# A four-layer graph network: node sums in one PSUM bank at register addresses, one wide comparison for four, another order of attention's steps

## The chip, the cores and the metric
One core of one Trainium2 chip runs the whole kernel as one launch. The metric is the device time in microseconds (us). The engines are TensorE (PE, matrix products), VectorE (DVE), ScalarE (ACT), GpSimd (POOL) and SyncE (SP); each runs its own stream in order, and they meet at semaphores. POOL issues the indirect DMAs (gathers and scatters of rows by an index list), SP the others.

## The reference
There are 3125 nodes of 256 channels and 50000 edges (src, dst). Each of four layers does x = x + gnn(norm(x)) + mix(norm(x)), then x = x + ffn(norm(x)).
- Layer 0: two edge sums with edge weights (segment_sum(val * h[col], row)), linear attention with elu features, and experts, 2 of 8.
- Layer 1: an edge sum, attention without features, and experts, 1 of 32 (argmax).
- Layer 2: a segment_max over edges, slice attention and a feed-forward part, and experts, 2 of 4, whose scores come from graph attention (GAT) over a second edge list of 32768 edges and loops:

```python
e = leaky_relu(a_src[src] + a_dst[dst], negative_slope=0.2)
ee = exp(e - e_max[dst])
denom = segment_sum(ee, dst, num_segments=M)
agg = segment_sum(h[src] * (ee / (denom[dst] + 1e-16))[:, :, None], dst, num_segments=M)
```
- Layer 3: two hypergraph convolutions (four edge sums), linear attention, and experts, 2 of 8.

## The kernel before
The nodes are 25 tiles (NT) of 125 (TP). EdgeGroups sorts each edge list into tiles of 128 edges that all belong to one tile of nodes (a group); records hold index and node within the group, and edge_group the group's number of every edge tile.

**run_slots** (L41) writes each engine's stream: a list of phases (lag, function), run slot by slot in the order of the list, phase by phase, a phase with lag 2 working on the piece two slots back. The loop is unrolled by 4 or 8 pieces. So the list is the order of an engine's work, written by hand. **reuse** (L530) is the wait that frees a buffer.

**GroupNumbers** (L63) gives an engine the group numbers of a batch in registers. At every second batch its sequencer runs a TENSOR_LOAD and register operations for two batches (2K values), all under line L74; it is done for a slot where batch and lag add up to an even number.

**sum_edges** (L419) runs six times with K = 4 edge tiles a batch and 104 batches. POOL gathers four tiles of rows (L462); in layer 0 ACT scales them (L476); DVE's choose makes the one-hot matrices, four comparisons of the column number with the records (L511); PE multiplies them with the rows (L495, 128x256, with 512 in layer 0); DVE's collect (lag 1) adds the four sums to the groups' places in SBUF (L521). Beside the passes of layer 3 run parts of its attention. **max_edges** (L1973) is the like for layer 2, with gathers (L2024) and a wide comparison for a batch (L2125).

**gat_sums** (L2408) has K = 5 and 56 batches and works on chip alone. DVE chooses (L2495, one wide comparison), ACT casts to bf16 (L2473), PE turns (L2447), ACT moves (L2478), PE's look_up (L2455, lag 1, reading node_parts at a register address) gives each edge its node's parts, DVE rates (L2501 to L2507, lag 2), ACT takes exp, DVE sends messages (L2514 to L2517, lag 3), PE's add_up (L2463, lag 3) multiplies five one-hot matrices with 20 message columns each, and DVE's take (lag 4) adds five results to the groups' places in sums (L2524). choose waits for out_made of the batch four back, since pick has four buffers.

**Experts.** Route (L786) lists rows by expert in tiles of 128 (56 tiles in layer 1). routed_experts (L1026): POOL gathers a tile's rows (L1059) four ahead and scatters the answers back (L1065) in the same stream; PE turns (L1087) and multiplies (L1096, L1105). The block ends at L1034. combine (L1162): SP loads the answers in node order (L1177), and DVE adds them to x (L1187).

**attention** (L1311) has two halves of 25 tiles. The first: products and totals on PE (L1361, L1367); its block ends at L1321, in layer 0 behind scatters that POOL runs beside it. The second, with the lags of before: PE queries (L1456, 0), mix (L1464, 2), turn (L1472, 4), output (L1480, 5); ACT split (L1498, 0), exp (L1503, 1), move (L1508, 4); DVE below (L1522, 0), join (L1528, 2), share_out (L1539 to L1544, 3), add (L1552, 5).

```python
run_slots(pe, NT, U, [(5, output), (4, turn), (2, mix), (0, queries)])
run_slots(dve, NT, U, [(5, add), (3, share_out)] + ([(2, join), (0, below)] if feature else []))
```

## Time and profile before

| | before |
|---|---|
| time, median of 3 runs | 8749.92 us (8748.47 to 8749.94) |
| the profiled execution's own time | 8754.34 us |
| its span | 8752.5 us |
| TensorE clock granted, mean | 0.752 of full |
| gathers and scatters (software queue) | 444.00 MB, 19.3% of 16 engines' span |

The page comes from one execution. Busy times are shares of a span of 8.75 ms with many stages, so each stage is read in its own window. The stages that the change touches, in us from the span's start: attention of layer 0, 683 to 938; edge sums, 939 to 1566, 2206 to 2758, 5951 to 6488, 6510 to 7047, 7121 to 7675 and 7696 to 8289; attention of layer 1, 2822 to 2974; experts of layer 1 and their combining, 3104 to 3331; GAT's node sums, 5140 to 5593. "issue" in a list of waits is time in which an engine waited for nothing that the profile shows; a "q" behind an engine's name is its sequencer, whose register work isn't counted as busy.

### The profile page before, as it was taken

Reading aid. Unit: us, or ns where it says so; the run is one execution under the profiler, and the core shown is the slowest. Engines: PE = TensorE matmul, PEld = TensorE weight load, DVE = VectorE, ACT = ScalarE, POOL = GpSimd, SP = SyncE. Lnnn points to the kernel's source line nnn. Section 1 sums busy time; section 2 is a strip of 40 time slices with the busy share of each in tenths; the row PEclk is TensorE's granted clock in tenths of the full one; section 3 lists DMA queues with packets and bytes.
Section 4 is the critical chain, followed back from the end, with each engine's and each line's share of the span. In section 5 each row is a group of like instructions: output and inputs, shape, how many; then the busy total and the mean of one; then the engine's idle time right before and its main releaser. Section 6 shows DMA issues by size and latency. Waiting matters only on the chain. (4 is left out here: it accounts for less than half of the span.)

```text
span 8752.5 us, 112798 instructions
## 1 busy us (share of the span) xinstructions
PE 5279.4 (60%) x23041; PEld 3707.5 (42%) x23042; DVE 4610.2 (53%) x12578; ACT 2016.9 (23%) x5790; POOL 4306.5 (49%) x4372
## 2 busy tenths in 40 slices
PE   2726677456787764787675644475555556656545
PEld 0104322346455532776464433363333334434434
DVE  8963566643664334777523543435545555555553
ACT  1002455233443212443334411130000000000012
POOL 4765566013673342664243720046767747767404
PEclk6967899768777856998786555596767777877758
DMA  0111233022332222222001000023343333433313
GB/s 11 4 22 26 69 89 88 8 81 80 104 104 60 55 61 67 84 83 59 4 12 21 9 3 0 32 82 98 105 101 105 105 84 104 99 100 103 77 44 108
DMA packets 324038, 558.10 MB, mean 64 GB/s; under 512 B 116962, under 2 KB 211684, under 8 KB 323428
## 3 DMA queue, kind: packets, MB, share of 16 engines
q0 software_dynamic: 190848, 444.00, 19.3%
q1 hardware_dynamic: 132964, 111.71, 4.7%
q8 instruction: 66, 1.08, 0.1%
q14 instruction: 160, 1.31, 0.0%
HBM read 483.88 MB, written 69.69 MB: 63 GB/s over the span
## 5 line engine op out<-in xcount | busy, mean ns | idle before, releaser
L495 PE MATMUL l_edges_psum<-l_edges_rows,l_edges_pick 128*125 128x256 f32 (+1 forms) x4160 | 1479.4, 517 | 974.3 <-DVE l_edges_pick L511 402.7
L495 PEld LDWEIGHTS l_edges_psum<-l_edges_rows,l_edges_pick 128*125 128x125 f32 x4160 | 1010.1, 254 | 1361.0 <-issue 706.2
L521 DVE TENSOR_TENSOR l_conv_sums<-l_conv_sums,l_edges_psum 125x257 f32 (+1 forms) x1664 | 701.2, 421 | 856.6 <-issue 520.3
L462 POOL DMA_INDIRECT l_edges_rows<-l_rows,l_edges_index x832 | 790.9, 951 | 505.1 <-issue 239.6
L462 POOL DMA_INDIRECT l_edges_rows<-l_table_edges,l_edges_index x832 | 793.2, 953 | 360.0 <-issue 242.0
L521 DVE TENSOR_TENSOR l_sums<-l_sums,l_edges_psum 125x512 f32 (+1 forms) x832 | 460.0, 553 | 376.1 <-issue 315.2
L199 POOL DMA_INDIRECT src_groups_record_slots<-src_groups_rec_s,src_groups_slot_s x400 | 518.3, 1296 | 217.8 <-issue 115.4
L2024 POOL DMA_INDIRECT l_edges_rows<-l_messages,l_edges_index x416 | 398.1, 957 | 333.9 <-PE l_edges_turned_p L2070 145.5
L495 PE MATMUL l_edges_psum<-l_edges_scaled,l_edges_pick 128*125 128x512 f32 x832 | 433.8, 677 | 188.0 <-DVE l_edges_pick L511 180.9
L462 POOL DMA_INDIRECT l_edges_rows<-l_table_nodes,l_edges_index x416 | 395.6, 951 | 216.7 <-issue 121.3
L462 POOL DMA_INDIRECT l_edges_rows<-l_table_mid,l_edges_index x416 | 396.1, 952 | 215.5 <-issue 122.5
L476 ACT ACTIVATE l_edges_scaled<-l_edges_rows,by_src_records 128x256 f32<-128x256 f32 x832 | 343.1, 494 | 270.7 <-PE l_edges_psum L495 259.2
L199 POOL DMA_INDIRECT gat_groups_record_slots<-gat_groups_rec_s,gat_groups_slot_s x256 | 254.6, 995 | 294.5 <-DMA gat_groups_rec_s<-gat_groups_rec 224.1
L2238 POOL DMA_INDIRECT l2f_gat_gathered_rows<-l2f_rows,l2f_edges_index x280 | 271.3, 969 | 215.3 <-DVE l2f_edges_index L2364 135.2
L2087 PE MATMUL l_edges_out_p<-l_edges_back_s,l_edges_pick 128*125 128x256 f32 x832 | 289.2, 440 | 128.3 <-DVEq L2138 127.2
L495 PEld LDWEIGHTS l_edges_psum<-l_edges_scaled,l_edges_pick 128*125 128x125 f32 x832 | 171.0, 213 | 450.4 <-issue 226.3
L511 DVE TENSOR_SCALAR l_edges_pick<-col,by_src_records 128x125 f32<-128x125 f32 x1248 | 282.6, 307 | 102.8 <-issue 85.8
L1059 POOL DMA_INDIRECT l2f_experts_rows<-l2f_normed,l2f_source_i x52 | 53.6, 1031 | 565.7 <-SPq L1034 545.1
L511 DVE TENSOR_SCALAR l_edges_pick<-col,by_dst_records 128x125 f32<-128x125 f32 x1248 | 281.5, 302 | 64.3 <-issue 59.0
L2119 DVE TENSOR_TENSOR_SCAN l_edges_scanned<-l_edges_break_s,l_edges_turned_p 128x512 f32<-128x512 f32 x208 | 242.5, 1208 | 50.9 <-issue 44.1
L287 PE MATMUL dst_groups_placed<-dst_groups_count 125*128 125x416 f16 x800 | 211.6, 348 | 88.0 <-DVE dst_groups_count L392 83.7
L392 DVE TENSOR_SCALAR dst_groups_count<-dst_groups_count,dst_groups_local,spare 125x128 f16<-125x128 f16 x800 | 260.8, 366 | 0.0
(980 smaller groups left out, 10785.6 us busy)
## 6 DMA issues: line engine op xcount, KB each, us to landing
l_edges_rows<-l_rows,l_edges_index POOLq DMA_INDIRECT x832, 2.7
l_edges_rows<-l_table_edges,l_edges_index POOLq DMA_INDIRECT x832, 2.8
l0f_e_w<-in_L_ffn_W SPq DMA_DIRECT2D x16, 512.0 KB, 9.9
l_edges_rows<-l_messages,l_edges_index POOLq DMA_INDIRECT x416, 2.7
l_edges_rows<-l_table_nodes,l_edges_index POOLq DMA_INDIRECT x416, 2.8
l_edges_rows<-l_table_mid,l_edges_index POOLq DMA_INDIRECT x416, 2.8
src_groups_record_slots<-src_groups_rec_s,src_groups_slot_s POOLq DMA_INDIRECT x400, 2.6
l_rows<-l_norm_out_s SPq DMA_DIRECT2D x50, 112.0 KB
```

Of the source, the lines that this page charges most:

```text
L199: self.core.nc.gpsimd.indirect_dma_start(out=self.record_slots, out_offset=bass.IndirectOffsetOnAxis(ap=self.slot_s[:, b, k:k + 1].bitcast ...
L287: ins = nc.tensor.matmul(placed[:, word, 0:et], part_hot[:, t % NB, word, :], tile_hot[:, t % NB, :], start=t == 0, stop=t == T - 1, skip_ ...
L392: ins = v.tensor_scalar(part_hot[:, t % NB, word, :], col_h[:, 0:128], part_f[:, t:t + 1], rec[:, t:t + 1, word], ALU.is_equal, ALU.mult)
L462: nc.gpsimd.indirect_dma_start(out=rows[:, q % NB, t % K, 0:D], out_offset=None, in_=table, in_offset=bass.IndirectOffsetOnAxis(ap=index[: ...
L476: ins = nc.scalar.activation(scaled[:, j % NP, k, i * D:(i + 1) * D], rows[:, j, k, :], ACT.Copy, scale=records[:, bass.ds(q * K + k, 1), ...
L495: ins = nc.tensor.matmul(psum[0:TP, j % NP, k, 0:W], pick[:, j % 4, k, :], source, start=True, stop=True)
L511: ins = v.tensor_scalar(pick[:, j % 4, k, :], core.col[:, 0:TP], records[:, bass.ds(q * K + k, 1), 1], None, ALU.is_equal)
L521: v.tensor_tensor(total, total, psum[0:TP, j % NP, k, 0:W].unsqueeze(1), ALU.add)
L2024: nc.gpsimd.indirect_dma_start(out=rows[:, q % NB, t % K, :], out_offset=None, in_=table, in_offset=bass.IndirectOffsetOnAxis(ap=index[:, ...
L2087: nc.tensor.matmul(out_p[0:TP, k, :], pick[:, j % 2, k, :], back_s[:, j % 2, k, :], start=True, stop=True)
L2119: ins = v.tensor_tensor_scan(scanned[:, j % 2, h, :], break_s[:, j % 2, :, :].rearrange("p k e -> p (k e)"), turned_p[:, h, :], -FAR, ALU. ...
L2238: nc.gpsimd.indirect_dma_start(out=gathered_rows[:, t, 0:20], out_offset=None, in_=table, in_offset=bass.IndirectOffsetOnAxis(ap=index[:, ...
```

## The change
It has four parts.
- gat_sums: the sums of all 25 groups stay in one PSUM bank (25 x 20 columns). It is zeroed by two products of zeros; add_up accumulates into the group's columns at a register address, with group numbers that PE's sequencer loads for it (late_numbers, lag 3). DVE's take, its group numbers and the semaphore taken go; at the end DVE adds the bank to sums once.
- sum_edges: choose makes the four one-hot matrices with one tensor_tensor.
- Experts where each row has one (layer 1): answers are stored in the order of the slots, by SP, as direct DMAs; combine gathers them by place_i with 25 indirect DMAs from POOL.
- attention: other lists for run_slots, with lags up to 3 in place of 5 and 2 in place of 3, and exp joined to split on ACT.

```diff
--- before.py
+++ after.py
@@ -507,9 +507,8 @@
...
                 reuse(dve, summed, q, j, 4, NB)
-                for k in range(K):
-                    ins = v.tensor_scalar(pick[:, j % 4, k, :], core.col[:, 0:TP], records[:, bass.ds(q * K + k, 1), 1], None, ALU.is_equal)
-                ins.then_inc(picked, 1)
+                v.tensor_tensor(pick[:, j % 4, :, :], core.col[:, 0:TP].unsqueeze(1).broadcast_to([128, K, TP]),
+                                records[:, bass.ds(q * K, K), 1:2].broadcast_to([128, K, TP]), ALU.is_equal).then_inc(picked, 1)
 
@@ -789,10 +788,13 @@
...
         self.spare_row = top * N
-        self.answer_rows = top * N + 128 * self.tiles
+        self.answer_rows = (0 if top == 1 else top * N) + 128 * self.tiles
         self.source_i, self.target_i = sb("source_i", [128, self.tiles], I32), sb("target_i", [128, self.tiles], I32)
...
         self.gate = sb("gate", [TP, top, NT])
+        self.in_slot_order = top == 1
+        if self.in_slot_order:
+            self.place_i = sb("place_i", [128, NT], I32)
 
@@ -948,6 +950,10 @@
...
             v.tensor_copy(pos_i[:], pos[:])
+            if to.in_slot_order:
+                v.memset(to.place_i[:], 0)
+                dve.drain()
+                v.tensor_copy(to.place_i[0:TP, :], pos[:])
             dve.drain()
@@ -1048,7 +1054,7 @@
...
         gathered = [core.software_dma_semaphore(f"{name}_gathered{b}") for b in range(NB)]
-        stored = [core.software_dma_semaphore(f"{name}_stored{b}") for b in range(NB)]
+        stored = [sem(f"stored{b}") if to.in_slot_order else core.software_dma_semaphore(f"{name}_stored{b}") for b in range(NB)]
         block = c.enter_context(nc.Block())
@@ -1071,9 +1077,22 @@
...
                     gather(s + NB)
-                store(s)
-            for j in range(NB):
-                pool.wait_ge(stored[j], 16 * (MT // NB))
+                if not to.in_slot_order:
+                    store(s)
+            if not to.in_slot_order:
+                for j in range(NB):
+                    pool.wait_ge(stored[j], 16 * (MT // NB))
+
+        @block.sync
+        def _(sp):
+            def keep(s, j):
+                sp.wait_ge(answers_done, s + 1)
+                sp.dma_start(answers[bass.ds(s * 128, 128), :], answer_s[:, j, :]).then_inc(stored[j], 16)
+
+            if to.in_slot_order:
+                run_slots(sp, MT, NB, [(0, keep)])
+                for j in range(NB):
+                    sp.wait_ge(stored[j], 16 * (MT // NB))
 
@@ -1164,29 +1183,38 @@
...
     with ExitStack() as c:
-        answer = c.enter_context(nc.sbuf_tensor(f"{name}_answer", [TP, top, NT, D], F32))
-        landed = [[c.enter_context(nc.semaphore(f"{name}_landed{k}_{i}")) for i in range(NT // U)] for k in range(top)]
+        answer = c.enter_context(nc.sbuf_tensor(f"{name}_answer", [128, top, NT, D], F32))
+        landed = [[core.software_dma_semaphore(f"{name}_landed{k}_{i}") if to.in_slot_order
+                   else c.enter_context(nc.semaphore(f"{name}_landed{k}_{i}")) for i in range(NT // U)] for k in range(top)]
         block = c.enter_context(nc.Block())
+
+        @block.gpsimd
+        def _(pool):
+            if to.in_slot_order:
+                for t in range(NT):
+                    nc.gpsimd.indirect_dma_start(
+                        out=answer[:, 0, t, :], out_offset=None, in_=answers,
+                        in_offset=bass.IndirectOffsetOnAxis(ap=to.place_i[:, t:t + 1].bitcast(U32), axis=0)).then_inc(landed[0][t // U], 16)
 
...
         def _(sp):
-            for i in range(NT // U):
+            for i in range(0 if to.in_slot_order else NT // U):
                 for k in range(top):
                     first = k * N + i * U * TP
-                    for mine, rows in in_parts(answer[:, k, i * U:(i + 1) * U, :], across(answers[first:first + U * TP, :])):
+                    for mine, rows in in_parts(answer[0:TP, k, i * U:(i + 1) * U, :], across(answers[first:first + U * TP, :])):
                         sp.dma_start(mine, rows).then_inc(landed[k][i], 16)
...
                 for k in range(top):
-                    dve.wait_ge(landed[k][i], 32)
+                    dve.wait_ge(landed[k][i], 16 * U if to.in_slot_order else 32)
                     for t in range(i * U, (i + 1) * U):
...
                         if top == 1:
-                            nc.vector.tensor_tensor(mine, mine, answer[:, k, t, :], ALU.add)
+                            nc.vector.tensor_tensor(mine, mine, answer[0:TP, k, t, :], ALU.add)
                         else:
-                            nc.vector.scalar_tensor_tensor(mine, answer[:, k, t, :], to.gate[:, k, t:t + 1], mine, ALU.mult, ALU.add)
+                            nc.vector.scalar_tensor_tensor(mine, answer[0:TP, k, t, :], to.gate[:, k, t:t + 1], mine, ALU.mult, ALU.add)
                     dve.drain()
@@ -1368,7 +1396,7 @@
...
 
-                run_slots(pe, NT, U, [(3, totals), (1, products)])
+                run_slots(pe, NT, U, [(0, products), (2, totals)])
 
@@ -1380,7 +1408,7 @@
...
 
-                run_slots(act, NT, U, ([(2, exp)] if feature else []) + [(0, stage)])
+                run_slots(act, NT, U, [(0, stage)] + ([(1, exp)] if feature else []))
 
@@ -1407,7 +1435,7 @@
...
 
-                run_slots(dve, NT, U, ([(2, join)] if feature else []) + [(1, take)])
+                run_slots(dve, NT, U, [(0, take)] + ([(1, join)] if feature else []))
                 dve.wait_ge(keys_used, NT)
@@ -1480,7 +1508,7 @@
...
 
-                run_slots(pe, NT, U, [(5, output), (4, turn), (2, mix), (0, queries)])
+                run_slots(pe, NT, U, [(0, queries), (1, mix), (2, turn), (3, output)])
 
@@ -1497,10 +1525,9 @@
...
                     ins.then_inc(high_made if feature else queries_done, 1)
-
-                def exp(t, j):
-                    act.wait_ge(q_split, t + 1)
-                    nc.scalar.activation(low[:, j, :, :], low[:, j, :, :], ACT.Exp).then_inc(exp_made, 1)
+                    if feature:
+                        act.wait_ge(q_split, t + 1)
+                        nc.scalar.activation(low[:, j, :, :], low[:, j, :, :], ACT.Exp).then_inc(exp_made, 1)
 
@@ -1508,7 +1535,7 @@
...
 
-                run_slots(act, NT, U, [(4, move)] + ([(1, exp)] if feature else []) + [(0, split)])
+                run_slots(act, NT, U, [(0, split), (2, move)])
 
@@ -1552,7 +1579,7 @@
...
 
-                run_slots(dve, NT, U, [(5, add), (3, share_out)] + ([(2, join), (0, below)] if feature else []))
+                run_slots(dve, NT, U, ([(0, below), (1, join)] if feature else []) + [(1, share_out), (3, add)])
 
@@ -2430,9 +2457,9 @@
...
         node_p = psum("node_p", [128, 2, 512])
-        out_p = psum("out_p", [128, 2, 512])
-        ready, picked, cast, turned, moved, nodes_made, rated_done, exp_made, messages_done, out_made, taken = (
-            sem(n) for n in ("ready", "picked", "cast", "turned", "moved", "nodes_made", "rated_done", "exp_made", "messages_done", "out_made", "taken"))
+        out_p = psum("out_p", [128, 512])
+        ready, picked, cast, turned, moved, nodes_made, rated_done, exp_made, messages_done, out_made = (
+            sem(n) for n in ("ready", "picked", "cast", "turned", "moved", "nodes_made", "rated_done", "exp_made", "messages_done", "out_made"))
         block = c.enter_context(nc.Block())
@@ -2456,11 +2483,17 @@
...
 
+            late_numbers = GroupNumbers(nc, edge_group, mybir.EngineType.PE, K, 3)
+            sums_p = out_p[0:TP, 0:NT * 20].rearrange("p (t w) -> p t w", t=NT)
+            nc.tensor.matmul(out_p[0:TP, 0:256], core.zeros[:, 0:TP], core.wide_zeros[:, 0:256], start=True, stop=False, skip_group_check=True)
+            nc.tensor.matmul(out_p[0:TP, 256:512], core.zeros[:, 0:TP], core.wide_zeros[:, 0:256], start=True, stop=False, skip_group_check=True)
+
             def add_up(q, j):
+                groups = late_numbers.of_batch(q, j)
                 pe.wait_ge(messages_done, q + 1)
-                reuse(pe, taken, q, j, 2, NB)
                 for k in range(K):
-                    ins = nc.tensor.matmul(out_p[0:TP, j % 2, k * 20:(k + 1) * 20], pick[:, j, k, :], message[:, j % 2, k, :], start=True, stop=True)
+                    ins = nc.tensor.matmul(sums_p[:, bass.ds(groups[k], 1), :], pick[:, j, k, :], message[:, j % 2, k, :], start=False, stop=False,
+                                           skip_group_check=True)
                 ins.then_inc(out_made, 1)
@@ -2486,7 +2519,6 @@
...
             v = nc.vector
-            numbers = GroupNumbers(nc, edge_group, mybir.EngineType.DVE, K, 4)
             v.tensor_copy(ident_b[:], core.ident[:])
@@ -2516,16 +2548,9 @@
...
 
-            def take(q, j):
-                groups = numbers.of_batch(q, j)
-                dve.wait_ge(out_made, q + 1)
-                for k in range(K):
-                    mine = sums[:, bass.ds(groups[k], 1), :]
-                    v.tensor_tensor(mine, mine, out_p[0:TP, j % 2, k * 20:(k + 1) * 20].unsqueeze(1), ALU.add)
-                    last = dve.drain()
-                last.then_inc(taken, 1)
-
-            run_slots(dve, Q, NB, [(0, choose), (2, rate), (3, send), (4, take)])
+            run_slots(dve, Q, NB, [(0, choose), (2, rate), (3, send)])
+            dve.wait_ge(out_made, Q)
+            v.tensor_tensor(sums[:], sums[:], out_p[0:TP, 0:NT * 20].rearrange("p (t w) -> p t w", t=NT), ALU.add)
 
```

## Rows read from the trace of the kernel before
**Rows 1.** The page's busy times: us, share of the span, instructions.
```profile
PE 5279.4 (60%) x23041; PEld 3707.5 (42%) x23042; DVE 4610.2 (53%) x12578; ACT 2016.9 (23%) x5790; POOL 4306.5 (49%) x4372
```
**Rows 2.** Windows: stretch, length, PE, PEld, DVE, ACT, POOL busy; PEclk, DMA.
```profile
939.00:1566.00 627.00, 433.80 (x832) 170.98 (x832) 387.02 (x835) 344.06 (x833) 395.11 (x416) 0.89 0.32 87
2206.00:2758.00 552.00, 426.35 (x1872) 267.60 (x1872) 345.66 (x1051) 239.65 (x833) 395.75 (x416) 0.76 0.37 99
5140.00:5593.00 453.00, 194.03 (x1120) 176.74 (x1120) 171.88 (x841) 85.44 (x168) 0.00 (x0) 0.50 0.00 0
7696.00:8289.00 593.00, 362.63 (x1282) 283.04 (x1282) 329.02 (x1033) 27.21 (x76) 397.96 (x416) 0.80 0.34 92
```
**Rows 3.** Timeline of PE, node sums: start, us, operation, idle before.
```profile
5319.55 0.79 PE L2447 MATMUL l2f_sums_turned_p<-l2f_sums_ident_b,l2f_sums_pick_b 128*125 128x128 bf16 x5 [2.00 <-ACT l2f_sums_pick_b L2473]
5325.20 0.72 PE L2455 MATMUL l2f_sums_node_p<-l2f_gat_node_parts,l2f_sums_pick_t 125*128 x5 [4.86 <-issue]
...
5329.91 0.80 PE L2447 MATMUL l2f_sums_turned_p<-l2f_sums_ident_b,l2f_sums_pick_b 128*125 128x128 bf16 x5 [1.80 <-ACT l2f_sums_pick_b L2473]
```
**Rows 4.** Line L74, node sums, then 5319 to 5326: ns min/median/max, starts.
```profile
L74 PEldq TENSOR_LOAD <-by_target_edge_group x29: 1099/2401/2407, 5144.6 to 5570.0; - x29
...
L74 PEldq FUSED_REGOPS  x11: 46/146/151, 5319.6 to 5324.7; - x11
```
**Rows 5.** Waits of PE in node sums: us, times, longest.
```profile
PE l2f_sums_node_p L2455 <- issue: 137.9, 29, 4.9
```
**Rows 6.** Groups of DVE in node sums: busy us, mean ns, idle before.
```profile
L2524 DVE TENSOR_TENSOR l2f_gat_sums<-l2f_gat_sums,l2f_sums_out_p 125x20 f32 x280 | 49.0, 175 | 179.3 <-issue 179.3
```
**Rows 7.** Lines L2125 and L74 in max_edges, 3858 to 3864.
```profile
L2125 DVEq FUSED_REGOPS  x1: 57/57/57, 3860.5 to 3860.5; - x1
L2125 DVE TENSOR_TENSOR l_edges_pick<-col,l_edges_last x1: 654/654/654, 3862.6 to 3862.6; 128x500 f32<-128x500 f32 x1
...
L74 DVEq TENSOR_LOAD <-by_dst_edge_group x1: 607/607/607, 3860.7 to 3860.7; - x1
```
**Rows 8.** Lines L511 and L74, first edge sum, 1207.4 to 1212.
```profile
L511 DVEq FUSED_REGOPS  x4: 80/83/86, 1207.4 to 1207.9; - x4
...
L74 DVEq TENSOR_LOAD <-by_src_edge_group x1: 603/603/603, 1208.1 to 1208.1; - x1
```
**Rows 9.** Lines L462 (second edge sum) and L2024 (max_edges): gathers.
```profile
L462 POOL DMA_INDIRECT l_edges_rows<-l_rows,l_edges_index x416: 942/949/1265, 2207.2 to 2728.5; - x139
...
L2024 POOL DMA_INDIRECT l_edges_rows<-l_messages,l_edges_index x416: 941/947/1409, 3448.1 to 4090.2; - x139
```
**Rows 10.** The page's costliest groups: gathers of max_edges.
```profile
L2024 POOL DMA_INDIRECT l_edges_rows<-l_messages,l_edges_index x416 | 398.1, 957 | 333.9 <-PE l_edges_turned_p L2070 145.5
```
**Rows 11.** Waits of PE in layer 1's experts, 3103 to 3315.
```profile
PE l1f_experts_turned_p L1087 <- DMA l1f_experts_rows<-l1f_rows,l1f_source_i: 35.1, 21, 8.8
```
**Rows 12.** Line L1034 on POOL, end of layer 1's experts.
```profile
L1034 POOLq DRAIN  x1: 9194/9194/9194, 3305.4 to 3305.4; - x1
```
**Rows 13.** Timeline of layer 1's combining: SP's loads and the last adds.
```profile
3314.83 7.06 SPq L1177 DMA_DIRECT2D l1f_combine_answer<-l1f_answers  x10
...
3327.53 3.61 DVE L1187 TENSOR_TENSOR x<-x,l1f_combine_answer 125x256 f32<-125x256 f32 x10 [0.81 <-DMA l1f_combine_answer<-l1f_answers]
```
**Rows 14.** Waits of PE in attention, layer 0, second half.
```profile
PE l_mix_at_mixed_p L1464 <- DVEq L1529: 58.4, 25, 5.5
```
**Rows 15.** Timeline of ACT in the same half: one tile's split.
```profile
831.15 0.62 ACT L1498 ACTIVATE l_mix_at_high<-l_mix_at_q_p,l_mix_bq 128x125 f32<-128x125 f32 x2 [4.60 <-PE l_mix_at_q_p L1456]
```
**Rows 16.** Groups of DVE in the same half.
```profile
L1528 DVE SCALAR_TENSOR_TENSOR l_mix_at_queries<-l_mix_at_high,l_mix_at_low 128x250 f32<-128x250 f32 x25 | 10.5, 420 | 4.7 <-issue 4.1
L1522 DVE TENSOR_SCALAR l_mix_at_low<-l_mix_at_high 128x250 f32<-128x250 f32 x25 | 8.2, 328 | 77.3 <-ACT l_mix_at_high L1498 77.2
```
**Rows 17.** Line L199 (POOL's scatters), 165 to 200.
```profile
L199 POOL DMA_INDIRECT src_groups_record_slots<-src_groups_rec_s,src_groups_slot_s x12: 1183/1194/10409, 163.9 to 199.9; - x12
```
**Rows 18.** Timeline of DVE beside them.
```profile
168.35 10.57 DVE L355 TENSOR_TENSOR dst_groups_rank<-dst_groups_rank,dst_groups_before 125x10000 f32<-125x10000 f32 x1
```

## The prediction
> **What bounds it now.** I read the busy times first: PE 60%, DVE 53%, POOL 49% of the span [rows 1]. No engine bounds the whole, so each edited stage is read by itself, by its window [rows 2]: 627.0 us for the first edge sum (POOL busy 395.1 of it, DVE 387.0), 552.0 for the second (two of layer 3 are like it: 537.0 each, a third takes 554), 453.0 for graph attention's node sums at a granted clock of 0.50, with every engine mostly idle, and 593.0 for the last edge sum. Idle everywhere means a chain; the timeline and waits show it.
>
> **Node sums (gat_sums, 56 batches), the largest term.** Over two slots PE turns at 5319.55 and again at 5329.91 [rows 3]: 10.4 us for an even slot; 28 pairs are the 453 us, so an odd one takes about 5.8. In the even slot turning ends at 5320.34 (5319.55 + 0.79), and the look-up starts at 5325.20 after 4.86 us that the trace calls issue. It is PE's sequencer loading ten group numbers for two batches: the load is 2.40 us at the median, 29 times, and the last of the register operations behind it starts at 5324.7 [rows 4]. All such waits are 137.9 us in 29 [rows 5]. PE's stream is in order, and the next comparison on DVE waits for out_made of the batch that add_up of this slot finishes, so slots don't overlap: what PE's sequencer does is the length of the slot.
>
> The change gives add_up numbers of its own, with lag 3. (j+1) and (j+3) are even together, so both loads fall in the same slot, one ahead of the look-up, one ahead of add_up. Each starts at an odd batch, five words past an even one, as the look-up's does, so I price it the same: 2.40 plus ten values at about 0.29, 5.35 us, which is about what the register operations span (5319.6 to 5324.9). 28 of them are 150, and a short first one 4: +155 us. Nothing covers it: messages_done has long come by then, and PE's array has nothing queued.
>
> What goes is on DVE: its own loads, and 280 additions of 0.175 us, 49.0 in all, with 179.3 us of issue before them [rows 6]. They run beside PE, so their removal pays only at the end, where the last slot of take (about 6.5 us) becomes one addition of 125x500 (0.65, as a 128x500 comparison takes [rows 7]): −6. The part is **+149**. Bounds: if the second load takes the shortest value seen, 1.10 [rows 4], 28 x 1.3 = 36 us less: +113. Above, a matmul that writes at a register address isn't in the trace. The nearest row is the register operation ahead of each comparison, 0.083 us [rows 8]: 280 of them are 23, the upper end, +172. I take 0, since they are issued while the array works on the tile before; nothing excludes 0. The zeroing matmuls are ahead of the loop, beside the first comparison: 0.
>
> On such loads the Trainium skill, "DMA: Bandwidth & Descriptors", section "Latency and other measured facts", gives a floor of about 600 ns. Here it is 2.40, above the floor; an estimate by the floor would make the part about +98.
>
> **Comparisons of sum_edges (six passes, 104 batches each).** Four tensor_scalars become one tensor_tensor as L2125 has it: 0.653 us for 128x500 [rows 7]. Their register operations are 0.19 apart [rows 8], so the last starts 0.57 after the first and ends some 0.2 later than one wide one would: a batch without a load gains 0.2. With a load more: the sequencer issues the four at 1207.4 to 1207.9, and the load starts only at 1208.1 [rows 8], and the adds wait for it. In max_edges the load starts 0.2 after the one comparison's register operation (3860.5, 3860.7) while DVE is busy [rows 7]. So 0.5 there, 0.35 per batch on the mean, 36 us a pass where DVE or its sequencer is the bound.
>
> Where it isn't: POOL's gathers. 416 run from 2207.2 to 2728.5, 1.256 each and 5.02 a batch, nearly without a wait [rows 9]. That pass is 552 long, so POOL bounds it and only the backlog behind the last gather shrinks: −9, and −10 in the third pass of layer 3; 0 in the 537 us passes. The first pass is longer than its POOL floor (416 x 1.256 = 522 of 627): −35. The last (593, beside the mixer's rows) is 5.70 a batch on the mean against 5.02, so DVE binds most of it: −30. Together −84; the ends are 0 and −36 x 6 = −216, which the POOL floor excludes beyond about −110.
>
> The wide comparison reads two SBUF operands beside POOL. In max_edges, with the same instruction, a gather takes 957 ns on the mean [rows 10], 951 in sum_edges (395.75 us over 416 [rows 2]); the longest is 1409 [rows 9]. 416 x 0.006 is 2.5 us for each of four POOL-bound passes: **+10**. Net **−74**.
>
> **Experts of layer 1 (one expert each).** Stores leave POOL for SP's queue, so gathers no longer stand behind a store that waits for an answer: PE waited 35.1 us for gathered rows [rows 11], of which one wait of 8.8 is the first, which stays; some 25 goes. SP's stores wait for answers_done, and behind them on SP stands nothing. At the end POOL's DRAIN of 9.19 us behind its last store [rows 12] gives way to the landing of one store; in the nearest rows the last of ten loads is issued at 3321.9 and the last adds start at 3327.53 [rows 13], so 5.6 at most. As the old end lies 2 us further from its last store than the drain alone, −5 to −9; I take −7. The combining pays: from the first SP load at 3314.8 to the end of the last add at 3331.1 it takes 16.3 us. It becomes 25 gathers on POOL at 1.256, 31.4, and a drain of 9 to 11 before the block ends, as behind that last store: 42 in all, +26. Clearing place_i adds some 0.4. −25 − 7 + 26 is **−6**, bounds −15 and +15.
>
> **Attention order (layers 0 and 1).** Only the second half of layer 0 isn't filled by PE: 58.4 us of waits before the mixing product in 25 tiles [rows 14], 2.3 each. With lags 0, 1, 2, 3 the wait becomes split 0.62 [rows 15], below 0.33 and join 0.42 [rows 16] in a row, with hand-overs about 1.8: −0.5 a tile at the mean of both clocks, −10. Lags of 3 for 5 also drop two slots that drain the pipeline: −8, and −1 to −2 in layer 1. The first halves end with POOL's scatters in layer 0 and PE is full in layer 1: 0. **−20**; bounds −60 (all the waits) and +10.
>
> **Sum.** 149 − 74 − 6 − 20 = +49 us on the profiled execution, 8754.3 (span 8752.5): 8803. That execution lies 4.4 over the median 8749.9, which the forecast refers to: **8799**. About 0.2% (17.5 us) can be told from no change.
>
> **Rivals.**
> (1) PE's second load costs nothing: the sequencer loads while it would wait anyway, and the node sums only lose DVE's part. For it: DVE's load and PE's run side by side. Against: the 4.86 us before every second look-up show that nothing hides the first load. Then 8799 − 155 = 8644, faster. It decides once more than 66 (49 + 17) of the 155 are hidden. Chance 0.10.
> (2) The second load is short (1.1 us at each), and 36 of the 150 go: 8763, and 8737 if the edge sums give 26 more (their POOL floor's −110): no measurable change. 0.12.
> (3) The wide comparisons don't pay, as POOL binds nearly all of the passes or the load still waits for the comparison: that part gives −20 in all, so 8853. 0.12.
> (4) The wide comparison holds up POOL's gathers. For it: a scatter beside the 10.57 us tensor_tensor of two SBUF operands at 168.35 took 10.41 against 1.19 at the median [rows 17, 18]. Against: 957 against 951 above. If each comparison delays one gather by the largest excess seen, 0.46, four POOL-bound passes lose 104 x 0.46 = 48 each, 190 together less the 10 counted: 8979; half of that, 8889. 0.08.
> The Trainium skill, "SBUF — State Buffer", section "SBUF: two separate sides", says that a two-SBUF-input DVE instruction and a GpSimd one that reads SBUF exclude one another for the whole instruction; the scatters agree, the gathers of max_edges hardly do.
>
> My own case has 0.58, with a range of its own of 8765 to 8840 (its lower end the short load's or more of attention's waits, its upper the register operations and part of the edge sums' gain missing). The range 8740 to 8855 leaves out (1) and (4). Faster 0.12 ((1), and a bit of (2)), same 0.12 (the rest of (2), and the low end of my own case), slower 0.76.
>
> **What would show it.** In node sums: PE loads 58 instead of 29, even slots of about 15.7 us instead of 10.4, window about 602; PE waits for issue before add_up, 28 times, 5 us. If that window stays at 450, rival 1. In edge sums: first pass about 592, last about 565, the 537s unchanged, with L511 at 0.65 x104 and gathers at 957. If those grow to 560 or more with gathers over 1000 ns, rival 4. In layer 1's experts: no wait of PE for gathered rows but the first, 9 us, a combining block of 42 us. In layer 0's second half: waits before mixing under 2 us a tile, about 150 us for the half. I am wrong in the sign if the register load overlaps with other work of PE's sequencer, which no row here shows.

## The result and the profile after

| | median us | range | ratio to before, 95% interval |
|---|---|---|---|
| before, beside the first measurement | 8749.93 | 8748.47 to 8754.12 | |
| changed, first measurement | 8823.03 | 8797.99 to 8845.48 | 1.0083 [1.0063, 1.0104] |
| changed, measured again (e5) | 8792.71 | 8774.76 to 8795.01 | 1.0046 [1.0032, 1.0059] |

The change makes the kernel slower, by 73 us in the first measurement and by 45.5 in the second (before: 8747.20 there). The changed kernel scatters more than the kernel before: 48 us over its first four times, against 6. The profiled execution is the fastest of those four, 8797.99 with a span of 8796.2, against 8754.34 and 8752.5 before.

The spans differ by 43.7 us. Differences of the moments at which stages begin put them in place (first gather of each edge sum, first comparison of the node sums):

| stretch | forecast for what was edited in it | difference of the profiles |
|---|---|---|
| layer 0's attention, to the first gather | −18 | −48.5 |
| first edge sum to the second | −35 | −30.8 (the pass itself −37.9) |
| second edge sum to layer 2's: pass, attention, experts, combining | −6.5, −2, −6 | −29.0 |
| layer 2 up to the node sums | 0 | +5.2 |
| node sums to layer 3's first pass | +149 | +147.1 |
| layer 3's passes one, two, three | +2.5, +2.5, −7.5 | +13.9, +11.8, −2.4 |
| its last pass, then the experts | −30, 0 | −29.5, +5.6 |

The windows, columns as in [rows 2]:

```profile
892.00:1480.00 588.00, 423.66 (x834) 165.79 (x835) 363.68 (x525) 343.18 (x832) 404.75 (x416) 0.91 0.35 93
2128.00:2674.00 546.00, 374.91 (x1818) 254.76 (x1856) 322.73 (x734) 238.72 (x832) 404.94 (x416) 0.81 0.38 100
5037.00:5635.00 598.00, 198.57 (x1124) 178.43 (x1124) 123.56 (x562) 85.39 (x168) 0.00 (x0) 0.50 0.00 0
5996.00:6532.00 536.00, 312.19 (x816) 209.86 (x816) 247.59 (x514) 0.00 (x0) 408.30 (x416) 0.70 0.37 101
7765.00:8322.00 557.00, 350.40 (x1276) 274.62 (x1276) 306.50 (x716) 25.96 (x75) 403.94 (x416) 0.80 0.37 98
```

The node sums take 598 us where they took 453, at the same granted clock of 0.50 and with DVE's busy time down from 171.88 to 123.56: 48 us of DVE's work went and 145 us of time came. The first edge sum is 588 against 627, the last 557 against 593.

The timeline of PE in the node sums, as [rows 3]:

```profile
5317.48 0.79 PE L2474 MATMUL l2f_sums_turned_p<-l2f_sums_ident_b,l2f_sums_pick_b 128*125 128x128 bf16 x5 [1.95 <-ACT l2f_sums_pick_b L2506]
5323.11 0.73 PE L2482 MATMUL l2f_sums_node_p<-l2f_gat_node_parts,l2f_sums_pick_t 125*128 x5 [4.84 <-issue]
5329.21 2.28 PE L2495 MATMUL l2f_sums_out_p<-l2f_sums_message,l2f_sums_pick 128*125 128x20 f32 x10 [5.36 <-issue]
5333.28 0.80 PE L2474 MATMUL l2f_sums_turned_p<-l2f_sums_ident_b,l2f_sums_pick_b 128*125 128x128 bf16 x5 [1.80 <-ACT l2f_sums_pick_b L2506]
```

From one turn to the next the even slot is 15.80 us (5317.48 to 5333.28), where it was 10.36. Ahead of the look-up stand 4.84 us of issue (4.86 before), and ahead of add_up (L2495) now 5.36 us of the same kind. The view of L74 and then the waits, against [rows 4, 5]:

```profile
L74 PEldq TENSOR_LOAD <-by_target_edge_group x58: 1087/2401/2407, 5041.7 to 5626.5; - x58
```

```profile
PE l2f_sums_out_p L2495 <- issue: 149.8, 29, 5.4
PE l2f_sums_node_p L2482 <- issue: 138.5, 29, 5.0
```

58 loads for 29, and 149.8 us of new issue in 29 waits, as long as the old 138.5 and on top of them.

POOL's gathers, from the groups (busy us, mean ns) and from the view of L462 in layer 3's first pass (ns min/median/max), against [rows 9, 10]:

```profile
L462 POOL DMA_INDIRECT l_edges_rows<-l_table_nodes,l_edges_index x416 | 408.4, 982 | 218.3 <-issue 119.7 <-ACTq L430 91.9 <-PE l_edges_psum L495 6.7
...
L462 POOL DMA_INDIRECT l_edges_rows<-l_rows,l_edges_index x416 | 404.9, 973 | 214.9 <-issue 125.5 <-ACT l_edges_index L469 88.5 <-PE l_edges_psum L495 0.9
L2051 POOL DMA_INDIRECT l_edges_rows<-l_messages,l_edges_index x416 | 397.5, 956 | 335.8 <-PE l_edges_turned_p L2097 146.9 <-issue 99.4 <-ACT l_edges_index L2058 89.5
```

```profile
L462 POOL DMA_INDIRECT l_edges_rows<-l_table_nodes,l_edges_index x416: 942/946/1454, 5995.9 to 6529.8; - x139
```

The median is 946, but the mean is 982 in this pass and 973 in layer 1's, where it was 951: a tenth of the gathers (41 of 416 in this pass) takes 0.1 to 0.5 us longer. max_edges, which the change doesn't touch, stays at 956.

Layer 1's experts and the combining, against [rows 11 to 13]:

```profile
PE l1f_experts_turned_p L1106 <- DMA l1f_experts_rows<-l1f_rows,l1f_source_i: 9.4, 2, 8.6
```

```profile
3188.45 0.94 POOL L1195 DMA_INDIRECT l1f_combine_answer<-l1f_answers,l1f_place_i  x1 [20.45 <-PEq L1185]
...
3218.54 0.95 POOL L1195 DMA_INDIRECT l1f_combine_answer<-l1f_answers,l1f_place_i  x1 [0.30 <-issue]
3221.22 1.77 DVE L1215 TENSOR_TENSOR x<-x,l1f_combine_answer 125x256 f32<-125x256 f32 x5 [4.38 <-DMA l1f_combine_answer<-l1f_answers,l1f_place_i]
3225.45 0.94 DVE L567 BATCH_NORM_STATS2 l_norm_stats<-x  x2 [2.46 <-PEq L3323]
```

PE waits for gathered rows twice, 9.4 us in all. POOL's first gather of the combining starts at 3188.45, its last at 3218.54, and the next stage begins at 3225.45: 37 us, of which only 6 lie behind the last gather.

Layer 0's second half of attention: its window in the kernel before and in the changed one (the granted clock is 0.67 before and 0.94 after), and PE's wait before the mixing product, against [rows 14]:

```profile
768.60:938.40 169.80, 109.71 (x450) 91.04 (x450) 57.49 (x176) 32.70 (x100) 60.17 (x48) 0.67 0.06 7
770.00:889.80 119.80, 71.84 (x450) 63.42 (x450) 56.85 (x176) 34.86 (x100) 59.76 (x48) 0.94 0.08 10
```

```profile
PE l_mix_at_mixed_p L1492 <- DVEq L1556: 46.6, 25, 5.6
```

### The profile page after: what moved, and what is told of

The parts are those of the page before. It is cut to its first block and busy times, and to the rows that moved or that the text cites. A ratio compares the mean times of both kernels' runs of the same rounds, so it can differ in the third digit from the quotient of the medians.

```text
span 8796.2 us, 108792 instructions
## 1 busy us (share of the span) xinstructions
PE 5191.8 (59%) x22935; PEld 3680.7 (42%) x23046; DVE 4431.1 (50%) x10429; ACT 2016.0 (23%) x5790; POOL 4324.8 (49%) x4341
## 5 line engine op out<-in xcount | busy, mean ns | idle before, releaser
L462 POOL DMA_INDIRECT l_edges_rows<-l_rows,l_edges_index x832 | 809.7, 973 | 411.8 <-issue 244.3
L462 POOL DMA_INDIRECT l_edges_rows<-l_table_edges,l_edges_index x832 | 808.5, 972 | 333.1 <-issue 247.1
L199 POOL DMA_INDIRECT src_groups_record_slots<-src_groups_rec_s,src_groups_slot_s x400 | 518.5, 1296 | 219.2 <-issue 116.7
L462 POOL DMA_INDIRECT l_edges_rows<-l_table_nodes,l_edges_index x416 | 408.4, 982 | 218.3 <-issue 119.7
L462 POOL DMA_INDIRECT l_edges_rows<-l_table_mid,l_edges_index x416 | 405.5, 975 | 217.9 <-issue 121.5
L199 POOL DMA_INDIRECT gat_groups_record_slots<-gat_groups_rec_s,gat_groups_slot_s x256 | 253.6, 991 | 281.2 <-DMA gat_groups_rec_s<-gat_groups_rec 210.4
L510 DVE TENSOR_TENSOR l_edges_pick<-col,by_src_records 128x500 f32<-128x500 f32 x312 | 212.3, 681 | 98.0 <-issue 77.4
L2527 DVE TENSOR_TENSOR l2f_sums_pick<-col,by_target_records 128x625 f32<-128x625 f32 x56 | 45.2, 810 | 409.2 <-PE l2f_sums_out_p L2495 408.9
```

Of the source, the lines that this page charges most:

```text
L199: self.core.nc.gpsimd.indirect_dma_start(out=self.record_slots, out_offset=bass.IndirectOffsetOnAxis(ap=self.slot_s[:, b, k:k + 1].bitcast ...
L462: nc.gpsimd.indirect_dma_start(out=rows[:, q % NB, t % K, 0:D], out_offset=None, in_=table, in_offset=bass.IndirectOffsetOnAxis(ap=index[: ...
L510: v.tensor_tensor(pick[:, j % 4, :, :], core.col[:, 0:TP].unsqueeze(1).broadcast_to([128, K, TP]), records[:, bass.ds(q * K, K), 1:2].broa ...
```

## The experiments

Each kernel ran beside the kernel before on the same chip, and the ratio is to that. e1 to e4 ran on one chip, e5 to e8 on a second and e9 to e12 on a third, with the kernel before at 8752.2, 8747.2 and 8744.5 us; where two experiments of different groups are compared, the differences to their own before are given.

**e1, the node sums alone:** the hunks in gat_sums; all else is the kernel before.

```diff
+            late_numbers = GroupNumbers(nc, edge_group, mybir.EngineType.PE, K, 3)
...
-            run_slots(dve, Q, NB, [(0, choose), (2, rate), (3, send), (4, take)])
+            run_slots(dve, Q, NB, [(0, choose), (2, rate), (3, send)])
```

> The kernel before with the node-sum part of the change alone. Theory (PE's second register load is serial with everything in its slot): the window of the node sums grows from 453 us to about 602, with 58 loads on PE, and the kernel takes about 8750 + 149 = 8899 us, the gathers of the edge sums staying at 951 ns. Rival (the four parts interact, for instance by where the granted clock of TensorE stands when a stage begins): the time is off 8899 by more than 15 us while the node-sum window itself is near 602.

8902.8 us (8896.1 to 8909.3) against 8752.2: +150.7, ratio 1.0176 [1.0159, 1.0193]. The waits of PE:

```profile
PE l2f_sums_out_p L2468 <- issue: 149.8, 29, 5.4
PE l2f_sums_node_p L2455 <- issue: 138.4, 29, 5.0
```

The same two groups of waits as in the changed kernel, 149.8 us of them new. The +149 of the forecast is shown, and the other parts aren't needed for it.

**e2, the wide comparison alone:** the hunk in sum_edges.

```diff
-                for k in range(K):
-                    ins = v.tensor_scalar(pick[:, j % 4, k, :], core.col[:, 0:TP], records[:, bass.ds(q * K + k, 1), 1], None, ALU.is_equal)
...
+                v.tensor_tensor(pick[:, j % 4, :, :], core.col[:, 0:TP].unsqueeze(1).broadcast_to([128, K, TP]),
```

> The kernel before with the wide comparison of sum_edges alone. Theory: the first and the last edge sum gain 30 to 38 us each, the four passes that POOL's gathers bind lose 5 to 12 us each but for what their backlog gives back, because gathers beside the wide comparison take 970 to 980 ns instead of 951; the sum is about -45, so 8705 us. Rival (the longer gathers in the changed kernel come from another part, such as the stage starting at another moment): gathers stay at 951 to 957 ns, and the sum is about -84 to -74, so 8666 to 8676 us.

8688.9 us (8685.4 to 8697.0): −63, ratio 0.9930 [0.9911, 0.9946]. The gathers' means by pass are 968 to 975 ns, so their delay belongs to this part, and that part of the theory holds. The total, −63, lies between the two numbers expected: layer 1's pass still gained 3.7 us net (543.4 against 547.1), as its shorter backlog outweighed the gathers.

**e3, the attention order alone:** the run_slots lists and the moved exp.

```diff
-                run_slots(pe, NT, U, [(5, output), (4, turn), (2, mix), (0, queries)])
+                run_slots(pe, NT, U, [(0, queries), (1, mix), (2, turn), (3, output)])
```

> The kernel before with the other order of attention's steps alone. Theory A (a shorter wait per tile keeps TensorE's granted clock up): the second half of layer 0's attention takes about 120 us instead of 170 at a granted clock over 0.9 in every execution, so about 8750 - 55 = 8695 us, and the runs agree within 10 us. Theory B (the order gives 10 us by itself and 8 by the shorter tail, and the clock of that half is chance): the times spread by 30 us or more, between 8695 and 8730, and a profile may show the half at a clock of 0.6 to 0.8 with a length of 145 to 155 us.

8717.1 us (8702.3 to 8736.6), −35, ratio 0.9965 [0.9952, 0.9977]. Both theories are half right: the half was 129 us long in the profile, shorter than B has it, but the times spread by 34 us as B says. The window of this run, and of e5, the changed kernel again:

```profile
770.00:900.00 130.00, 80.25 (x450) 70.24 (x450) 58.43 (x176) 34.92 (x100) 60.28 (x48) 0.88 0.08 9
```

```profile
770.00:896.00 126.00, 76.94 (x450) 67.61 (x450) 57.00 (x176) 34.92 (x100) 60.24 (x48) 0.89 0.08 9
```

**e4, layer 1's slot order alone:** the hunks in Route, route, routed_experts and combine.

```diff
-                store(s)
+                if not to.in_slot_order:
+                    store(s)
```

> The kernel before with layer 1's answers kept in slot order, stored by SP and gathered by POOL. Theory: PE's waits for gathered rows fall from 35 to about 9 us and its stage from 189 to 155, the end of the block loses 10 us, the combining gains 19, together about -25: 8725 us. Rival (the part is worth what was forecast, -6, and the rest came with another part): 8744 us, with the combining block at 42 us.

8735.1 us (8730.9 to 8738.6), −17, ratio 0.9980 [0.9971, 0.9990]: the time lies between the two, 10 us above the theory and 9 below the rival. The profile is the theory's: from the first product to the last add it took 202.8 us, where it took 225.3, the wait for gathered rows fell to 9.6 us, and the combining block was as short as in the changed kernel. Where the kernel lost some 5 of these 22 us isn't known.

**e5, the changed kernel again**, with an empty diff.

> The changed kernel once more, unedited, for its spread (8798 to 8845 us in its first four times). Theory: its four parts add up to 8752 + 151 - 63 - 35 - 17 = 8788 us in the mean, and the spread comes from the granted clock of the second half of layer 0's attention: in this profile that half is 115 to 150 us long where its clock is below 0.94, and other stages agree with the first profile within 3 us. Rival: that half is as before (120 us at 0.94) and the difference lies in the edge sums, with gathers on the mean well over 975 ns.

8792.7 us (8774.8 to 8795.0), 5 us from the 8788 that the parts give; against their own kernels before it is +45.5, where the four parts give +35. Neither account of the spread is shown: in this profile the half is 124 us long at a lower clock than the first profile's 0.94, 5 us longer than there, and gathers are at 970 to 982 ns in both. Executions at 8845 us were never profiled.

**e6, the changed kernel with the node sums of before:** e1's hunks taken back.

```diff
-            late_numbers = GroupNumbers(nc, edge_group, mybir.EngineType.PE, K, 3)
...
+            run_slots(dve, Q, NB, [(0, choose), (2, rate), (3, send), (4, take)])
```

> The changed kernel with the node sums of the kernel before: three of the four parts. Theory (the parts add up): 8752 - 63 - 35 - 17 = 8637 us, and 151 below the changed kernel. Rival (they interact): about 8670, which is 151 below the changed kernel's first median of 8823, while the sum of the single parts misses it by 30 us.

8639.1 us (8637.5 to 8660.5), ratio 0.9883 [0.9868, 0.9898]: the parts add up, to 2 us of the 8637 expected (−108 against its own before, where the three single parts give −115), and it is 153.6 below e5.

**e7, eight buffers.** Beside the loop of eight, the slots are as before:

```diff
-        K, NB = 5, 4
+        K, NB = 5, 8
```

> The kernel before, with eight buffers for the one-hot matrices of the node sums in place of four (and a loop of eight slots), so that a comparison no longer waits for the sums of four batches back. Theory (the slots are serial by that wait, with PE's register load inside): two slots fall from 16.0 us to the next bound, DVE's stream with its own loads, about 14 to 14.5 us by its busy time and loads, or to PE's own 12.4; the window falls from 453 to 350 to 415 us and the kernel to 8650 to 8712 us. Rival (the chain within a slot, comparison to cast to turn, is the bound whatever the buffers): the window stays within 10 us of 453.

8722.4 us (8712.6 to 8728.7), ratio 0.9970 [0.9958, 0.9982]; PE's part of the window fell from 443.7 to 415.6. The timeline of PE: two slots are 13.8 us here (5300.23 to 5314.03), 14.8 on the mean.

```profile
5300.23 0.79 PE L2447 MATMUL l2f_sums_turned_p<-l2f_sums_ident_b,l2f_sums_pick_b 128*125 128x128 bf16 x5 [4.43 <-ACT l2f_sums_pick_b L2473]
...
5309.07 0.79 PE L2447 MATMUL l2f_sums_turned_p<-l2f_sums_ident_b,l2f_sums_pick_b 128*125 128x128 bf16 x5 [0.24 <-ACT l2f_sums_pick_b L2473]
...
5314.03 0.80 PE L2447 MATMUL l2f_sums_turned_p<-l2f_sums_ident_b,l2f_sums_pick_b 128*125 128x128 bf16 x5 [1.28 <-ACT l2f_sums_pick_b L2473]
```

```profile
DVE l2f_gat_sums L2524 <- issue: 179.9, 271, 5.7
DVE l2f_sums_pick L2495 <- issue: 22.3, 35, 3.3
DVE l2f_sums_message L2514 <- issue: 17.6, 52, 0.7
```

The second fence is DVE's waits: 179.9 us of issue before take, its own register loads in it, and 40 more before the comparisons and messages; with 168.8 busy that is 389 of the 415.6. The chain through four buffers was a bound, and DVE's stream is the next one, 28 us further down. The kernel gained 25 us, where 35 to 97 were expected.

**e8, three kinds of comparison** in layer 3's first three passes: four short ones with two SBUF operands, the wide one as control, and the wide one with the column numbers in PSUM.

```diff
+                if name == "l3_edges0_0":
+                    for k in range(K):
+                        ins = v.tensor_tensor(pick[:, j % 4, k, :], core.col[:, 0:TP],
+                                              records[:, bass.ds(q * K + k, 1), 1].broadcast_to([128, TP]), ALU.is_equal)
...
+                column = column_p[:, 0:TP] if name == "l3_edges1_0" else core.col[:, 0:TP]
```

> The wide comparison everywhere but in two passes of layer 3: the first pass has four tensor_tensors of 128x125 with two SBUF operands, the third pass the wide one with the column numbers in PSUM, so one SBUF operand; the second pass is a control. Theory A (two SBUF operands keep POOL's gathers from their reads): the control is at 972 to 976 ns a gather, the third pass at 951 to 953, the first at 965 or more. Theory B (a long instruction of DVE does it, whatever its operands): the third pass is at 970 or more as well, and the first, with short instructions, at 951 to 957.

8673.2 us (8663.1 to 8680.4), ratio 0.9914 [0.9899, 0.9929], −74 against its own before, where e2 has −63. The gathers by pass (groups: busy us, mean ns), and the comparisons of the first and third pass (ns min/median/max):

```profile
L464 POOL DMA_INDIRECT l_edges_rows<-l_table_nodes,l_edges_index x416 | 395.6, 951 | 217.3 <-issue 123.0 <-ACTq L430 90.9 <-PE l_edges_psum L497 3.4
...
L464 POOL DMA_INDIRECT l_edges_rows<-l_table_edges,l_edges_index x416 | 405.9, 976 | 163.6 <-issue 120.9 <-ACTq L430 37.2 <-PE l_edges_psum L497 5.5
...
L464 POOL DMA_INDIRECT l_edges_rows<-l_table_mid,l_edges_index x416 | 393.5, 946 | 216.0 <-issue 124.0 <-ACT l_edges_index L471 89.6 <-PE l_edges_psum L497 2.4
```

```profile
L516 DVE TENSOR_TENSOR l_edges_pick<-col,by_dst_records x416: 272/282/362, 5908.6 to 6426.3; 128x125 f32<-128x125 f32 x139
...
L521 DVE TENSOR_TENSOR l_edges_pick<-l_edges_column_p,by_dst_records x104: 669/678/680, 7089.8 to 7604.1; 128x500 f32<-128x500 f32 x104
```

951, 976 and 946 ns. The wide comparison takes the same 0.68 us with its column in PSUM, and yet the gathers run undisturbed, so length alone isn't it (B falls). The means make it look as if short comparisons with two SBUF operands did nothing (A's third number, 965 or more, falls). The single gathers say otherwise. Here is one of each kind that begins while a comparison runs: in the changed kernel (wide), in the first pass of e8 (eight short ones in a row, merged in the view) and in its third (column in PSUM):

```profile
6060.50 0.68 DVE L510 TENSOR_TENSOR l_edges_pick<-col,by_dst_records 128x500 f32<-128x500 f32 x1
6060.56 1.44 POOL L462 DMA_INDIRECT l_edges_rows<-l_table_nodes,l_edges_index  x1 [0.30 <-issue]
...
5908.58 1.70 DVE L516 TENSOR_TENSOR l_edges_pick<-col,by_dst_records 128x125 f32<-128x125 f32 x8
5910.02 1.08 POOL L464 DMA_INDIRECT l_edges_rows<-l_table_nodes,l_edges_index  x1 [0.30 <-issue]
...
7127.27 0.68 DVE L521 TENSOR_TENSOR l_edges_pick<-l_edges_column_p,by_dst_records 128x500 f32<-128x500 f32 x1
7127.33 0.95 POOL L464 DMA_INDIRECT l_edges_rows<-l_table_mid,l_edges_index  x1 [0.30 <-issue]
```

The first gather ends 0.82 us behind the end of its comparison, the second 0.82 us behind the end of its eight, and the third takes no notice. Counted over the passes: in the changed kernel's first pass of layer 3, 64 of 416 gathers begin while a comparison runs, 41 of them take over 1.04 us, up to 1.45, and no other gather of the pass does; each of the 41 ends 0.81 to 0.83 us after the comparison. In the control it is 37 of 58, in the pass with short comparisons 11 of 83, up to 1.08 us, in the pass with PSUM none of 52. Ten gathers of the first of these passes begin within 0.03 us of their comparison's start; they take 0.95 us as ever, and the comparison 0.71 in place of 0.68. So a gather and a comparison with two SBUF operands wait for one another, whether the comparison is long or short; its length only sets how much a gather can lose (A's mechanism, with A's price for short ones too high). The third pass took 519.9 us from first to last gather, against 529.7 in e2.

**e9, a longer wait.** On e3, layer 0's comparison is done three times:

```diff
+                    for _ in range(2):
+                        v.tensor_scalar(low[:, j, :, :], high[:, j, :, :], 0.0, None, ALU.min)
+                        dve.drain()
                     v.tensor_scalar(low[:, j, :, :], high[:, j, :, :], 0.0, None, ALU.min)
```

> The new order of attention's steps alone, with the comparison that makes the lower half of the features done three times in layer 0's second half (twice for nothing), which puts about 0.8 us more wait before each mixing product, 2.6 where it is 1.8. Theory A (the granted clock of that half follows the length of TensorE's waits): the clock falls from 0.87 or 0.9 towards 0.67 and the half takes 160 us or more. Theory B (the clock goes with the order or with chance): it stays at 0.85 to 0.94, and the half takes about 125 + 25 x 0.8 = 145 us.

8756.2 us (8747.6 to 8761.6), ratio 1.0011 [1.0002, 1.0020]: 39 us over e3 (47 by the differences to their own before), where the added waits are 25 x 0.8 = 20. The window, and PE's waits before the mixing product, 2.7 us each:

```profile
770.00:949.00 179.00, 110.30 (x450) 95.56 (x449) 73.97 (x226) 34.87 (x100) 60.12 (x48) 0.71 0.06 7
```

```profile
PE l_mix_at_mixed_p L1464 <- DVEq L1531: 68.2, 25, 7.3
```

The granted clock is 0.71 where e3 has 0.88, and the half takes 179 us instead of 129. Theory A holds, for the one added length that was tried.

**e10, one load for both.** On e1; look_up's load of four batches brings add_up's numbers too:

```diff
-                groups = numbers.of_batch(q, j)
...
+                parts = load(q - 2, 4)
+                late[:], look[:], last[:] = parts[:2], parts[2:], parts[2:3]
```

> The node sums of the changed kernel in the kernel before, but PE's sequencer loads the numbers of add_up and look_up together: one load of twenty words per two slots instead of two loads of ten. Theory (a load costs 2.40 us whatever it brings, and each value 0.29): 28 loads of 2.40 go, the window falls from 597 to about 530 us, and the kernel takes 8747 + 150 - 67 = 8830 us. Rival (a load's time goes with its words): the window stays at 585 to 597.

8885.2 us (8881.9 to 8887.2), ratio 1.0159 [1.0144, 1.0175]; PE's part of the window, from the zeroing products on, is 584.4 us, where it was 596.4. The load in the view of its line, and PE's waits:

```profile
L2443 PEldq TENSOR_LOAD <-by_target_edge_group x29: 614/4736/4747, 5135.0 to 5697.6; - x29
```

```profile
PE l2f_sums_node_p L2477 <- issue: 276.0, 28, 10.3
```

The theory falls: a load of twenty words takes 4.74 us, one of ten 2.40. Joining them left 276.0 us of issue where there were 288.2. But the number of words isn't all: the load of fifteen words that starts at the list's first word took 1.59 us, while the twenties start at odd multiples of five words.

```profile
L2443 PEldq TENSOR_LOAD <-by_target_edge_group x1: 1594/1594/1594, 5137.9 to 5137.9; - x1
```

Twenty words at a better start weren't run.

**e11, the change with eight buffers.** e1 with the edit of e7.

> The node sums of the changed kernel in the kernel before, with eight buffers for the one-hot matrices. Theory (PE's own stream is the bound once slots overlap, and the second load stands in it): two slots take 12.4 + 5.35, about 17.8 us, the window is 495 to 510 us, and the kernel takes about 8800 us, still over the kernel before. Rival (with slots that overlap, the second load hides): the window is 415 us or less, as where DVE takes the sums with eight buffers, and the kernel takes 8720 or less.

8754.2 us (8746.9 to 8763.0), ratio 1.0011 [1.0002, 1.0020]; PE's part of the window is 454.8 from the first turn to the last sum. The timeline of PE, and its waits before add_up:

```profile
5310.41 0.77 PE L2447 MATMUL l2f_sums_turned_p<-l2f_sums_ident_b,l2f_sums_pick_b 128*125 128x128 bf16 x5
5315.61 0.71 PE L2455 MATMUL l2f_sums_node_p<-l2f_gat_node_parts,l2f_sums_pick_t 125*128 x5 [4.43 <-issue]
5321.72 2.28 PE L2468 MATMUL l2f_sums_out_p<-l2f_sums_message,l2f_sums_pick 128*125 128x20 f32 x10 [5.41 <-issue]
5323.84 0.78 PE L2447 MATMUL l2f_sums_turned_p<-l2f_sums_ident_b,l2f_sums_pick_b 128*125 128x128 bf16 x5
...
5326.69 0.77 PE L2447 MATMUL l2f_sums_turned_p<-l2f_sums_ident_b,l2f_sums_pick_b 128*125 128x128 bf16 x5
```

```profile
PE l2f_sums_out_p L2468 <- issue: 144.8, 28, 5.4
```

Two slots are 16.3 us (5310.41 to 5326.69) and PE idles only for its sequencer, 4.43 and 5.41 us, so its stream is the bound, as the theory has it; but the two slots are 1.5 us shorter than forecast. The wait before the look-up is 4.43 us here, where it was 4.84 to 4.86, and PE's groups follow one another without a gap; what makes up the rest wasn't looked for. The rival's 415 falls too. With eight buffers the change to the node sums costs 39 us on PE (454.8 against e7's 415.6) and 34 us in the kernel (+10 against its before, where e7 has −25), not 151. The second load isn't hidden for that: its 144.8 us still stand in PE's stream. The change costs less here because e7 is bound not by PE's stream but by DVE's, which the change shortens.

**e12, the best of it.** Three parts of the change, the four tensor_scalars of before in layer 3's first two passes, the column in PSUM in its third, and e7's eight buffers.

> Three parts of the change without the node sums, with eight buffers in the node sums of before, four narrow comparisons in the first two passes of layer 3 and the column numbers in PSUM in its third. Theory (all of it adds up): 8639 - 11 - 13 - 10 - 28 = 8577 us. Rival (parts take from one another): 8600 or more.

8572.7 us (8570.7 to 8579.3) against 8744.5, ratio 0.9805 [0.9792, 0.9818]. The node sums and layer 3's first pass in its windows, columns as in [rows 2]:

```profile
5032.00:5451.00 419.00, 193.72 (x1120) 176.65 (x1120) 169.15 (x830) 85.43 (x168) 0.00 (x0) 0.50 0.00 1
5818.00:6340.00 522.00, 300.14 (x816) 203.97 (x816) 269.36 (x822) 0.00 (x0) 394.93 (x416) 0.74 0.38 104
```

The parts add up to within 5 us, and this version is faster than both kernels.

## Why the prediction came out as it did

The forecast was 8799 in a range of 8740 to 8855 for medians of 8823 and 8793, slower by 49 us where 73 and 45.5 were measured. The sign comes from one term that was right. That the size is close is in part luck: measured alone, the four parts give +151, −63, −35 and −17, together +35, where the forecast has +49, and the misses of −15 and −11 against +11 partly cancel.

- **Node sums, +149.** Measured +150.7 alone (e1). In the profiles PE takes 151 us longer from the first turn to the last sum (443.7 and 594.7), where +155 was forecast, and the end behind it is 6 us shorter, as forecast. Both loads stand in one slot, at 5.35 us forecast and 5.2 on the mean of 29, nothing covers them, and a register address on the result costs nothing: the products of add_up are 0.377 us at the median in both kernels. Of the reasons, "slots don't overlap" carries most of it: with eight buffers (e7, e11) the change costs 34 us. The price of 2.40 us was right because both loads start at odd batches, as the prediction says; it isn't the price of ten words in general (see the last section).
- **Comparisons, −74.** Measured −63. −35 and −30 in the first and last pass became −38 and −29. What was mis-sized is the contention: 416 x 0.006 us a pass was taken from max_edges, and 416 x 0.022 to 0.031, 9 to 13 us, came. The row was of the same instruction, but its mean was misread: in max_edges before the change only 13 of 416 gathers begin while a comparison runs, and 12 of them take 1.06 to 1.41 us, as in the edge sums, where 38 to 85 of 416 begin so. It is how the two streams meet that differs, and not what one gather loses; "the gathers of max_edges hardly do" is wrong for the gathers that meet a comparison. Rival (4), that the comparison holds up the gathers, is so in mechanism, at a quarter of the price that it was given.
- **Attention order, −20.** Measured −35, and −48.5 in the profile of the changed kernel for layer 0. The wait was forecast at 1.8 us a tile and is 1.86 on the mean (46.6 us in 25), and the tail gave 7 of its 8. The failed step is "−0.5 a tile at the mean of both clocks": it held the clock where it was. The granted clock rose from 0.67 to between 0.88 and 0.94, and in e9, with 0.8 us put back, it is 0.71. The old order, with waits of 2.3 to 2.4 us, has 0.67 in the profile before and up to 0.75 in those of the runs that keep it; that 2.7 us in e9 stand beside 0.71 says that the length isn't all of it.
- **Experts of layer 1, −6.** Measured −17 alone. The stage lost 34 us and not 25, as 8.4 us of waits for ACT's hidden rows went as well, the end of the block lost 10 and not 7, and the combining grew by 19 and not 26: the next stage began 6 us after its last gather, where a drain of 9 to 11 was assumed from behind the stores.
- **What stays open.** Why the changed kernel's first four times reach 8845, and its median is 30 us over that of e5, wasn't found; the granted clock of layer 0's attention differs between executions (0.88 and 0.94 seen), which is worth some 10 us in the profiles at hand, not 47. What inside the chip keeps a gather from running beside two SBUF operands isn't shown, only that it waits for their end.

The Trainium skill, "SBUF — State Buffer", section "Who interferes with whom", says that a DVE instruction with two SBUF inputs contends with a GpSimd instruction that reads SBUF, and one with at most one SBUF input, outside the 2-port modes, doesn't. The control and the third pass of e8 agree with it (976 and 946 ns), and so do the gathers that begin beside a short comparison (up to 1.08 us), though their pass has a mean of 951.

## What to carry to other kernels

Work moved off a busy-looking engine pays only if it isn't given to the sequencer of the one on which the slot's chain runs: count the register loads of both, and look for "issue" ahead of an instruction with a register address. Break the chain first (here four more buffers), then choose who does the work. Where POOL's indirect gathers bind a stage, give DVE's wide instructions a PSUM operand or keep them short, and look at the gathers that begin beside such an instruction, not at the mean of all.

## What the runs showed of the hardware

- Where a load of numbers into registers starts counts as much as how many words it brings. PE's took 2.40 us for ten words at odd multiples of five words, 1.09 to 1.10 for ten at the list's start, 1.59 for fifteen there, and 4.74 for twenty at odd multiples of five. DVE's eight words took 0.60. DVE's ten words in the node sums before start at multiples of ten, and alternate between 1.07 to 1.09 us, at multiples of twenty, and 2.30 us halfway between, as in the first two here (ns min/median/max). A list padded so that every load starts well wasn't run.

```profile
L74 DVEq TENSOR_LOAD <-by_target_edge_group x2: 1089/1694/2299, 5162.2 to 5177.3; - x2
```

- A gather of POOL that began over 0.05 us into a comparison of DVE with two SBUF operands, with 0.2 us or more of it left, ended 0.81 to 0.83 us after it, so it took up to 1.45 us in place of 0.95.
- Four tensor_scalars a batch hold gathers up a little too: in layer 3's first pass before the change 23 gathers that begin during one take 1.00 to 1.03 us, where beside the comparison with its column in PSUM none takes over 0.95. The means hardly tell it (951 and 946 ns, 949 and 948 in e12).
- 0.8 us more wait a tile in attention, 20 us in all, cost 39 us in the kernel and 50 in the profiled half, beside a granted clock of 0.71 for 0.88.
